# The output stage of a graph network, taken apart and put inside the macro steps of the third edge layer

**Trace summary.** The page is one execution under the profiler, slowest core; times in us unless marked ns, Lnnn a source line. Parts: engine busy times, 40 slices in busy tenths (PEclk is TensorE's granted clock), DMA queues, the critical chain, the costliest instruction groups (busy, mean ns, idle before and its releaser), DMA issues. The chain is left out here.

```text
span 7173.0 us, 130890 instructions
## 1 busy us (share of the span) xinstructions
PE 5217.2 (73%) x31389; PEld 3841.4 (54%) x31389; DVE 4371.6 (61%) x11536; ACT 4015.6 (56%) x7978; POOL 4807.2 (67%) x5058
## 2 busy tenths in 40 slices
PE   2677777777777587788887888677777777777777
PEld 1455555555555455555555555455555555555666
DVE  3266666666666576666676666466666666556555
ACT  0555555555555466666666666455555555554444
POOL 1477777777777677777777777577777777776000
PEclk7888888888888788888788888777777777777899
DMA  6455555555555455555555555444445544444211
GB/s 112 123 148 148 148 148 148 147 147 148 149 148 148 121 157 154 162 156 155 157 158 157 159 157 149 116 138 138 136 138 138 139 139 138 138 139 119 61 53 46
DMA packets 508560, 983.18 MB, mean 137 GB/s; under 512 B 131573, under 2 KB 305821, under 8 KB 507850
## 3 DMA queue, kind: packets, MB, share of 16 engines
q0 software_dynamic: 242336, 683.47, 35.7%
q1 hardware_dynamic: 265514, 291.34, 13.7%
HBM read 927.02 MB, written 47.28 MB: 136 GB/s over the span
## 5 line engine op out<-in xcount | busy, mean ns | idle before, releaser
L746 POOL DMA_INDIRECT gbuf_e<-htab,src_t x4992 | 4755.9, 953 | 1789.6 <-issue 1496.9
L894 PE MATMUL psum<-gbuf_e,onehot_e 128*128 128x264 f32 (+1 forms) x9984 | 3256.6, 476 | 26.3 <-DVE gbuf_e L1013 23.0
L894 PEld LDWEIGHTS psum<-gbuf_e,onehot_e 128*128 128x128 f32 x9984 | 2221.4, 235 | 509.4 <-issue 29.4
L1013 DVE TENSOR_TENSOR gbuf_e<-gbuf_e,psum 128x1024 f32<-128x1024 f32 x1248 | 1490.8, 1214 | 86.5 <-ACT psum L781 73.1
L761 ACT ACTIVATE onehot_e<-iota,nd_t 128x128 f32<-128x128 f32 x4992 | 1488.4, 388 | 35.6 <-PE psum L894 35.2
L1024 DVE TENSOR_TENSOR acc<-acc,psum 128x264 f32 (+1 forms) x2496 | 1063.9, 426 | 433.1 <-PE psum L894 340.9
L781 ACT ACTIVATE psum<-dif_e 128x128 f32<-128x128 f32 x312 | 87.7, 281 | 1881.2 <-DVE dif_e L1088 1880.8
L900 PE MATMUL psum<-ident,alpha_e 128*128 128x128 f32 x312 | 139.6, 447 | 1358.8 <-DVE alpha_e L1043 1351.1
L1038 DVE TENSOR_TENSOR alpha_e<-psum,gbuf_e 128x128 f32<-128x128 f32 x312 | 117.0, 375 | 1374.9 <-DMA gbuf_e<-htab,src_t 1374.5
L900 PEld LDWEIGHTS psum<-ident,alpha_e 128*128 128x128 f32 x312 | 54.2, 174 | 1516.3 <-DVE alpha_e L1043 1506.7
L881 PE MATMUL psum<-a_dst,onehot_t_e 128*128 x14976 | 771.5, 170 | 23.1 <-ACT onehot_t_e L775 11.7
(11 more groups left out here) (243 smaller groups left out, 4783.0 us busy)
## 6 DMA issues: line engine op xcount, KB each, us to landing
dl_e<-nd_dram SPq DMA_DIRECT2D x312, 512.0 KB
gbuf_e<-htab,src_t POOLq DMA_INDIRECT x4992
ea_e<-in_ea_b SPq DMA_DIRECT2D x1664, 16.0 KB
link_e<-link_dram SPq DMA_DIRECT2D x312, 64.5 KB
htab<-row_e SPq DMA_DIRECT2D x98, 132.0 KB
link_dram<-link_s SPq DMA_DIRECT2D x13, 516.0 KB, 17.7
htab<-row_n SPq DMA_DIRECT2D x25, 264.0 KB
row_o<-htab SPq DMA_DIRECT2D x25, 264.0 KB
```

What stands on the lines that cost most here:

```text
L746: pool.indirect_dma_start(out=gbuf[:, M % SLOTS, t, 0:ROW], out_offset=None, in_=d["htab"][l], in_offset=bass.IndirectOffsetOnAxis(ap=m["s ...
L894: last = X.matmul(psM[:, step % BANKS, 0:W], onehot[:, M % 2, t + j, :], gbuf[:, M % SLOTS, t + j, :], start=j == 0, stop=j == J - 1)
L1013: V.tensor_tensor(rows, rows, exP[:, t, :].unsqueeze(3).to_broadcast([P, 4, H, C]), ALU.mult).then_inc(weighted, 1)
```

**Starting point.**

| what | value |
|---|---|
| median of 3 runs | 7164.59 us (7164.56 to 7170.68) |
| the profiled execution: its own time, its span | 7174.73 us, 7173.0 us |
| mean granted TensorE clock over the span | 0.817 of full speed |
| busy share of the span: TensorE, VectorE, ScalarE, GpSimd | 73%, 61%, 56%, 67% |
| gathers (line 746): number, GpSimd busy time, mean of one | 4992, 4755.9 us, 953 ns |
| HBM read and written | 927.02 MB, 47.28 MB |

**Task.**

```python
def gat(x, src, dst, ...):                 # the edge part of each layer, per head
    alpha = leaky_relu(a_src[src] + a_dst[dst] (+ a_edge), 0.2)
    m = segment_max(alpha, dst)
    ex = exp(alpha - m[dst])
    return segment_sum(h[src] * ex / segment_sum(ex, dst)[dst], dst)

# L1, on x of 6250 x 256, with self loops
xn  = layer_norm(x, ln1_g, ln1_b)
out = gat(xn @ W, ...) + xn @ W_res + bias
out = layer_norm(out, ln2_g, ln2_b)
ff  = gelu_tanh(out @ ffn_w1 + ffn_b1) @ ffn_w2 + ffn_b2     # 256 -> 1024 -> 256
x   = layernorm(x + out + ff)
```

**Change tried.** The output stage becomes part of the third layer's steps.

`nodes_out` is gone. The third call of `edges` gets `out` and does its work. A range that is ready goes through attention, residual and norm in the two steps that follow ("front"); two ranges form a duo, whose feed-forward is split over one step for the up projections (with GELU on ScalarE) and the next for the down projections. The sums and the last norm come in the steps behind, and the store is issued by SyncE.

The norm's gain `ln2_g` is multiplied into `w1` and into a diagonal matrix once. The matrix carries the skip path through TensorE, and the biases go through a matmul with a row of ones. In the third layer the summing ring has three PSUM banks in place of four, since the duos use banks 3 and 7. To make room in SBUF, tensors used only in the first two layers are freed ahead of the third, the table `of` is stored once per step, and `dl` has one buffer in place of two in all layers. VectorE takes `shift` from `onehot_t` instead of `dl`.

```diff
+DUOS = -(-WINDOWS // 2)
+UP_AT = {ready_macro(duo_ranks(k)[-1]) + 3: k for k in range(DUOS)}
+DOWN_AT = {M + 1: k for M, k in UP_AT.items()}
+SUM_AT = {M + 2: k for M, k in UP_AT.items()}
...
-        for l in range(3):
-            phase(edges, A, m, d, psum, l)
-        phase(nodes_out, A, m, d, psum, out)
+            for l in range(2):
+                phase(edges, A, m, d, psum, l)
+        phase(edges, A, m, d, psum, 2, out)
...
+    psO = psum[:, 0, P:3 * P]
-    psM = psum[:, 4:8, :]
+    psM = psum[:, 4:4 + BANKS, :]
+    pair_bank = (3, 7)
+    banks = BANKS if l < 2 else BANKS - 1
...
-        dl = sb("dl", [P, 2, G, P], BF16)
+        dl = sb("dl", [P, G, P], BF16)
...
             # SyncE, load_macro(M)
-                    if M >= 2:
-                        sp.wait_ge(onehot_t_ready, M - 1)
-                        sp.wait_ge(shift_ready, M - 1)
+                    if M >= 1:
+                        sp.wait_ge(onehot_t_ready, M)
...
             # SyncE, loop over M
+                    if l == 2 and M == 1:
+                        sp.dma_start(w1[:, :, :], ...).then_inc(w_in, 16)
+                        sp.dma_start(w2[:, :, :], ...).then_inc(w_in, 16)
+                    if l == 2 and M - 2 in RANK_AFTER:
+                        load_front(RANK_AFTER[M - 2])
+                    if l == 2 and M - 1 in SUM_AT:
+                        load_duo(SUM_AT[M - 1])
+                    if l == 2 and M - 4 in SUM_AT:
+                        store_duo(SUM_AT[M - 4])
...
             # ScalarE
+                def gelus(k, q):
+                    n = len(duo_ranks(k)) * P
...
+                    for c in (2 * q, 2 * q + 1):
+                        act.wait_ge(up, FT * k + c + 1)
+                        X.activation(g[:, c, 0:n], psum[:, pair_bank[c % 2], 0:n], ACT.Gelu_apprx_tanh,
+                                     bias=fb1[:, c:c + 1]).then_inc(gelu, 1)
...
+                def last_body(M):
...
+                    if going is not None:
+                        front_normal(going)
+                    if k_out is not None:
+                        last_normal(k_out)
+                    if more:
+                        edge_distances(M + 1, 0, G // 2)
+                    if begun is not None:
+                        front_factors(begun)
+                    gelu_pair(0)
+                    if more:
+                        edge_distances(M + 1, G // 2, 3 * G // 4)
+                    gelu_pair(1)
+                    if more:
+                        edge_distances(M + 1, 3 * G // 4, G)
+                        edge_onehot(M + 1)
+                    gelu_pair(2)
+                    if going is not None:
+                        front_turned(going)
+                    if M + 2 < MACROS:
+                        node_onehot(M + 2, lambda: gelu_pair(3))
+                    else:
+                        gelu_pair(3)
+                    if begun is not None:
+                        front_root(begun)
+                    if k_sum is not None:
+                        last_root(k_sum)
+                    if more:
+                        exponentials(M + 1)
...
             # TensorE
+                def ups(k, q):
...
+                    else:
+                        pe.wait_ge(gelu, FT * k + 2 * q)
+                    for c in (2 * q, 2 * q + 1):
+                        for kk in range(KT):
+                            last = X.matmul(psum[:, pair_bank[c % 2], 0:n], w1[:, kk, c * P:(c + 1) * P],
+                                            o_t[:, kk, 0:n], start=kk == 0, stop=kk == KT - 1)
+                        last.then_inc(up, 1)
...
+                    if k_up is not None:
+                        ups(k_up, 0)
+                    if k_down is not None:
+                        downs_begin(k_down)
                     to(2)
...
                         turn_logits(M + 1)
...
+                    if k_up is not None:
+                        ups(k_up, 1)
+                    if k_down is not None:
+                        downs(k_down, 0, 0, FT // 2)
                     to(4)
...
                         move_ends(M + 1)
+                    if going is not None and l == 2:
+                        front_turn(going)
+                    if k_up is not None:
+                        ups(k_up, 2)
+                    if k_down is not None:
+                        downs(k_down, 0, FT // 2, FT)
                     to(6)
...
+                        ups(k_up, 3)
...
+                        downs(k_down, 1, 0, FT // 2)
                     to(7)
...
+                        downs(k_down, 1, FT // 2, FT)
                     to(8)
...
+                    if M == 0 and l == 2:
+                        fold_bias()
...
             # VectorE, body(M): between rescale and add_sources
+                    if l == 2 and going is not None:
+                        node_scale(going)
+                    if k_out is not None:
+                        last_scale(k_out)
...
+                            front_maxima(begun, ns[begun])
...
             # VectorE, after carries(M + 1)
+                    if begun is not None and l == 2:
+                        front_rows(begun, ns[begun])
...
             # VectorE, after differences(M + 1)
+                    if k_sum is not None:
+                        for i in duo_ranks(k_sum):
+                            last_sums(i)
```

More of the change, by code:

```diff
@@ L100, in build @@
         m["acc"] = sb("acc", [P, TILES, MSG])
-        m["a_dst3"] = [sb(f"a_dst3_{b}", [P, TILES, 3, H], BF16) for b in range(2)]
+        m["a_dst3"] = [sb("a_dst3_0", [P, TILES, 3, H], BF16)]
         m["e_self"] = sb("e_self", [P, TILES, H])
@@ L594, in edges @@
     W = MSG if l == 2 else ROW
-    dl_in = [sem(f"dl_in{b}" + n_) for b in range(2)]
+    dl_in = sem("dl_in" + n_)
     ea_in = [sem(f"ea_in{b}" + n_) for b in range(2)]
@@ L609, in edges @@
                               "res_mm", "res_ready", "res_out"))
+    (own_in, own_used, res_in, res_used, x1_in, dm_ready, f_ready, on_ready, o_tr, o_t_ready, o_t_used, up, gelu,
+     down, sum_ready, var2_ready, sd2_ready, scale2_ready, out_ready, stored, w_in, fb_mm, fold_ready) = (
+        sem(k + n_) for k in ("own_in", "own_used", "res_in", "res_used", "x1_in", "dm_ready", "f_ready", "on_ready",
+                              "o_tr", "o_t_ready", "o_t_used", "up", "gelu", "down", "sum_ready", "var2_ready",
+                              "sd2_ready", "scale2_ready", "out_ready", "stored", "w_in", "fb_mm", "fold_ready"))
     psA = psum[:, 0, 0:G * H]
+    psO = psum[:, 0, P:3 * P]
     psT = psum[:, 1, 0:P]
@@ L664, in edges @@
             e_sum = sb("e_sum", [P, H])
+        if l == 2:
+            w1 = sb("w1", [P, KT, FF])
+            w2 = sb("w2", [P, FT, F])
+            fb1 = sb("fb1n", [P, FT])
+            diag = sb("diag", [P, KT, P])
+            own_row = sb("own_row", [P, ROW])
+            res = sb("res", [P, F])
+            x1 = sb("x1", [P, 2, F])
+            mm = sb("mm", [P, H])
+            mt = sb("mt", [P, H])
+            dm = sb("dm", [P, 2, H])
+            f = sb("f", [P, 2, H])
+            dn = sb("dn", [P, H])
+            o = sb("o", [P, F])
+            ow = sb("ow", [P, F])
+            on = sb("on", [P, F])
+            o_t = sb("o_t", [P, KT, 2 * P])
+            g = sb("g", [P, FT, 2 * P])
+            yy = sb("yy", [P, 2, F])
+            stat = sb("stat", [P, 6])
+            mv = sb("mv", [P, 2])
+            var = sb("var", [P, 1])
+            sd = sb("sd", [P, 1])
+            rstd = sb("rstd", [P, 1])
+            nmr = sb("nmr", [P, 1])
+            stat2 = sb("stat2", [P, 2, 6])
+            mv2 = sb("mv2", [P, 2, 2])
+            var2 = sb("var2", [P, 2])
+            sd2 = sb("sd2", [P, 2])
+            rstd2 = sb("rstd2", [P, 2])
+            nmr2 = sb("nmr2", [P, 2])
         def windows_of(eng, M, q):
-            a = M * G + q * (G // 4)
-            _, w = nc.values_load_multi_w_load_instructions(m["of"][0:1, a:a + G // 4:J], engines=[eng],
+            a = M * S + q * (S // 4)
+            _, w = nc.values_load_multi_w_load_instructions(m["of"][0:1, a:a + S // 4], engines=[eng],
                                                             min_val=0, max_val=WINDOWS)
@@ L754, in _, with edge_distances @@
                 X = nc.scalar
-                def edge_onehot(M):
-                    if M >= 2:
+                def edge_distances(M, a, b):
+                    if a == 0 and M >= 2:
                         act.wait_ge(summed, (M - 1) * S)
-                    for t in range(G):
+                    for t in range(a, b):
                         at = M * G + t
@@ L766, in edge_onehot, with node_onehot @@
                                  ).then_inc(onehot_ready, 1)
-                def node_onehot(M):
+                def node_onehot(M, between=None):
                     b = M % 2
-                    act.wait_ge(dl_in[b], 16 * (M // 2 + 1))
```

(149 more changed lines are left out.)

376 lines of the change are left out of this document (128 added, 248 removed).

**Estimate beforehand.** The prediction took the gather to set the third layer's pace, 20.1 us a step, also after the change. Its sum was 7165 - 531 (output stage) + 30 (bunching, weights, ring) + 55 (drain) = 6719 us; it predicted 6720, between 6670 and 6810.

**Outcome.** The kernel now needs 5.4% less time.

| | before | after |
|---|---|---|
| median | 7164.58 us (4 runs) | 6778.73 us (4 runs, 6776.07 to 6787.92) |
| profiled execution's span | 7173.0 us | 6778.6 us |
| first to last gather of the third layer | 4522.4 to 6611.9 us: 2089.5 us | 4511.7 to 6698.6 us: 2186.9 us |
| from the last gather to the end | 561.1 us | 80.0 us |

The ratio of the times is 0.9464, with a 95% interval of 0.9450 to 0.9478. The median falls by 385.9 us, the span of the profiled execution by 394.4 us. The 394.4 us are 481.1 us behind the last gather, plus 10.7 us ahead of the third layer, less 97.4 us in the third layer, which became longer.

A forecast was written before the change was run, and what follows sets the result against it.

The forecast's parts named there:

- The gather sets the third layer's pace before.: Third layer before the change: 93.6 steps of 20.1 us in 1880 us, sixteen gathers each; the other engines wait.
- 531 us leave the end, and 50 to 60 us of drain remain behind the last step.: Kernel's end: the 531 us output stage goes; the last ranges' dependent steps remain, about two and a half pair periods.
- the 55 us that the sum allowed: Behind the last step: drain of attention, up, down, sum and store, estimated at 50 to 60 us, entered as 55.
- 30 us for bunching, loading the weights and the smaller ring.: Third layer: allowance of 0.3 us a step, 30 us in all, for bunching, starting weight loads and smaller accumulator ring.
- TensorE's average busy time, 17.7 us a step: Third layer: TensorE's 14.4 us a step plus 3.3 us of moved work gives 17.7 us, still under 20.1.
- Three gather buffers and two lighter steps absorb most of it.: Third layer: up and down steps hold about 21.3 us each; buffers, existing waits and two lighter steps should absorb most.
- such a delay in the up step alone: Third layer, up step: exponentials come later because GELUs and square roots stand before them on ScalarE; no separate size.
- the prediction counted 3.3: Third layer, TensorE: 25 duos' up and down projections average 3.3 us a step over 104 steps.
- 13.84 us of TensorE: Third layer: each of 25 duos adds some 13.84 us on TensorE, 6.92 up and 6.92 down.

**Why the prediction was right, and where 60 us were missed.**

The time was forecast as 6720 us, within 6670 to 6810 us, and measured as 6778.73 us. The kernel became faster because the work of the output stage, which ran alone for 531 us at the end, now runs while the third layer waits for gathers. Two runs with every second gather of that layer left out show the room. Without the change the layer shrinks from 2089.5 to 1446.6 us, so 643 us of it was waiting that other engines could use. With the change it shrinks only from 2186.9 to 2130.4 us: the room is used up.

- *The gather sets the third layer's pace before.* Right: halving the gathers took 643 us from the layer.
- *531 us leave the end, and 50 to 60 us of drain remain behind the last step.* Right in the main. From the last gather to the end it was 561.1 us and is 80.0 us now. The last step's sums are in `acc` 37.4 us after the last gather, so the drain behind them is 42.6 us, some 12 us less than the 55 us that the sum allowed.
- *30 us for bunching, loading the weights and the smaller ring.* This is the step that failed, as the mis-sized term of the sum: the layer became 97 us longer. The prediction set TensorE's average busy time, 17.7 us a step, against the pace of 20.1 us. But a step is a chain that goes back and forth between TensorE, VectorE and ScalarE, from the logits over the differences to the exponentials, and work put between its links lengthens it even where the engine is idle elsewhere. From logits to differences the up steps took 14.77 us and the down steps 16.83 us, where each step took 10.56 us before.
- *Three gather buffers and two lighter steps absorb most of it.* Also wrong. Of the two steps behind, only the second was lighter: the sum step took 22.83 us, the one after it 16.52 us. In the sum step the square root of the last norm and a table load hold the exponentials back by 4.59 us; the prediction had such a delay in the up step alone, where it was 3.08 us. The four steps of a duo sum to 85.5 us against 80.4 us of gathers, so they were too long together, and a longer lead could not make that good: releasing a gather buffer in two halves, the first one earlier, gave back 30 of the 97 us in the layer and 19 us of the time.

That TensorE's average came out near its forecast, at 18.1 us a step (1616.17 us busy in 1880 us, at 21.1 us a step), was luck in part. The groups of the moved matmuls in the kernel after, 4800 to 6500 us, are these: up projections, down projections, skip path and biases.

```profile
L1147 PE MATMUL psum<-o_t_e,w_e 128*128 128x256 f32 x600 | 178.3, 449 | 0.0
L1165 PE MATMUL psum<-w_e,g_e 128*128 128x256 f32 x608 | 150.5, 392 | 0.0
L1157 PE MATMUL psum<-diag_e,o_t_e 128*128 128x128 f32 x148 | 45.2, 461 | 0.0
L1155 PE MATMUL psum<-brow,ones 1*128 1x256 f32 x74 | 43.4, 686 | 1.1 <-issue 0.7
```

They sum to 417.4 us, or 5.2 us a step, where the prediction counted 3.3. It priced the up and down projections alone; the skip path and the biases, which the change puts on TensorE, stood at nothing and took 1.1 us a step. Against this, the sum matmuls of the edges became cheaper, from 11.2 to 9.8 us a step.

How the 97 us came about shows best without the gathers' limit. With every second gather left out, four steps took 55.2 us in the kernel before and 84.9 us in the changed one. So the moved work lengthens the engines' chain by 29.7 us a duo. The prediction counted 13.84 us of TensorE for it, and the room was 25.2 us, from 55.2 to the 80.4 us of four steps of gathers. Of the 29.7 us, 14.4 lie between logits and differences, where TensorE's projections stand, 8.9 between differences and exponentials, where ScalarE's roots stand, and 6.4 between exponentials and the next logits.

The largest part of the 97 us is TensorE's feed-forward between the links. With half of its matmuls left out the layer's gathers took 2088.7 us and the kernel 6674.68 us, and the whole loss was gone. This does not make it the only cause: the four steps were only 5 us over the gathers' time, and a cut of this size takes away more than that. ScalarE's order has a share of its own: with the square roots behind the exponentials the layer took 2152.1 us and the kernel 6751.02 us, 28 us less, though more than half of the exponentials' delay was left. The shares overlap, since each removes a part of one chain. That the place of the matmuls costs the time, and not only their amount, is argued from the steps and not shown, as no run put them elsewhere. TensorE as a whole was not full: in the changed kernel with half the gathers it was busy 87% of the time while GpSimd waited 1064 us for its sums. The three-bank ring shows no part in it: alone, in the kernel before, it left the layer at 2083.9 us, and in the changed kernel no idle time before the sums is put down to it.

The time fell by 385.9 us where about 446 us were forecast. The 60 us between them are in the main this one term, 97 us in place of 30. Another 8.5 us is what the profiled executions, which fell by 394.4 us, differ from the medians. Against this, 5 us more than forecast went behind the last gather (481.1 against 476 us), and 10.7 us ahead of the third layer. Where these 10.7 us come from stays open, and part is spread: the layer's first gather starts at 4522.1 to 4522.8 us in three traces of the kernel before and its variants, and at 4509.3 to 4518.2 us in five of the changed kernel and its variants.

The Trainium skill, "Perfetto Trace Analysis", section "Optimization Strategy", says that interleaving regimes in which different engines are the most contended may help. This trace agrees: 481.1 us went from the end and 97.4 us came back. The same section says that a gap that keeps returning on the engine that should be saturated can mean too few buffers. Here GpSimd's gap of up to 5.5 us returned every 85 us, and an earlier release of the buffer gave back only 30 of 97 us in the layer. Behind this gap stood mainly the chain.

**What to carry to other kernels.**

Before moving a stage into another's waiting, measure the room by taking away part of what sets the pace, and compare it with the length that the moved work adds to the step's chain, not with average busy time. Look for a place for anything that needs another activation table where no link of the chain waits behind it: here moving two square roots behind the exponentials gave 28 us. For the moved matmuls such a place is worth a try; no run here tried one. After the move, ask again which engine sets the pace: here it was no longer the gather.

**What the runs showed of the hardware.**

- GpSimd issued the gathers of the kernel before one every 1.25 us where it had nothing to wait for: 0.95 us busy and 0.30 us idle. Sixteen of them make 20.0 of the 20.1 us of a step.

- TensorE's sum matmuls took less time on the mean because more of them ran at the upper of the clock's two levels (1.2 and 2.4 GHz). From 4800 to 5900 us their records at the upper level took some 400 ns and those at the lower some 650 ns, in both kernels; 62% of them stood at the upper level before the change, 80% after it, and 78% in the kernel before with half the gathers. The granted clock of the third layer, a mean of the two levels, rose from 0.79 to 0.83 of full speed with the change, while TensorE's busy share rose from 72% to 86%. With half the gathers it was 0.88 at 95% busy in the kernel before. Busy share alone does not order the clock: the output stage of the kernel before had 0.91 at 77% busy. The sum matmul of 128 x 272 fell from 501 to 451 ns on the mean. The groups by shape, 4800 to 6500 us, show it for the kernel before:

```profile
L894 PE MATMUL psum<-gbuf_e,onehot_e 128*128 128x272 f32 x2701 | 943.6, 501 | 2.0 <-issue 0.6
```

and for the kernel after:

```profile
L1074 PE MATMUL psum<-gbuf_e,onehot_e 128*128 128x272 f32 x2579 | 787.1, 451 | 47.4 <-DVE gbuf_e L1269 47.3
```

- A load of an activation table took 1283 ns in every record, and nothing beside it shows: in one sum step of the changed kernel the root ends at 5282.87 us, the load starts at 5282.90 us and takes 1.28 us, and the exponentials start at 5284.19 us. The Trainium skill, "ScalarE: Activation LUTs", section "What ACT_TABLE_LOAD costs", states the same 1283 ns for the load, and this trace agrees. It adds a drain of about 1380 ns for every switch. Here the exponentials followed the load within 0.01 us, so the measurement decides: 1.3 us for a switch.
